# A ninth embedding table looked up by one-hot products, a new order of TensorE's work, and VectorE's subtraction in two halves

## The diff under test

Field 1 (1250 rows) joins the tables looked up by one-hot products, as the ninth and last. It has ten chunks: VectorE makes seven of its one-hot matrices, ScalarE three, and TensorE does 20 products. Its rows are gathered no more: 68 indirect DMAs and 17 banks (t0 to t16) are left. The two early turns come after lookups 6 and 7. `ORDER` is new; at its end, `a2/2 a2/3` stand ahead of `g15`, and `b2` ahead of `d3`. Last, for every table, VectorE's subtraction is done in two halves, the first ahead of its last two comparisons. The buffers are now one each rather than slices of one, sized for the table that needs the most.

```diff
@@ -36,16 +36,19 @@
 N_FIELDS = len(VOCAB)
 N = N_FIELDS + 1
 NJ = N - 1
-LOOKUP_ROWS = 1000
-LOOKED_UP = [f for f in range(N_FIELDS) if VOCAB[f] == LOOKUP_ROWS][:8]
+LOOKED_UP = [f for rows, n in ((1000, 8), (1250, 1)) for f in [f for f in range(N_FIELDS) if VOCAB[f] == rows][:n]]
 K = len(LOOKED_UP)
 GATHERED = [f for f in range(N_FIELDS) if f not in LOOKED_UP]
 G = len(GATHERED)
 SLOTS = [0] + [f + 1 for f in LOOKED_UP + GATHERED]
-VC = 8
-VP = LOOKUP_ROWS // VC
+VP = 125
+VCS = [VOCAB[f] // VP for f in LOOKED_UP]
+VC_ACT = [2 if vc == 8 else 3 for vc in VCS]
+VC_DVE = [vc - a for vc, a in zip(VCS, VC_ACT)]
+KINDS = sorted(set(VCS))
+ROW_AT = [sum(KINDS[:KINDS.index(vc)]) for vc in VCS]
+ROW_COLS = sum(KINDS)
 LOADS = 3
-VC_ACT = 2
 ID_ROWS, ID_RUN, ID_PITCH = 3, 172, 174
 IDS = ID_ROWS * ID_RUN
 
...
@@ -105,12 +108,12 @@
 
 
 ORDER = """
-t0 t1 t2 t3 t4 g0 g1 t5 t6 g2 t7 g3 g4 t8 g5 t9 g6 t10 g7 a0/0 a0/1 a0/2 a0/3 t11 b0 g8 a1/0 g9 t12 a1/1 a1/2 a1/3 t13 g10 g11 t14 g12 t15 c0 g13 b1 t16 a2/0 g14 a2/1 c1 t17 g15 a2/2 a2/3 d3 b2 a3/0 a3/1 a3/2 e3/0 a3/3 e3/1 e3/2 e3/3
+t0 t1 t2 t3 t4 g0 g1 t5 g2 t6 t7 g3 g4 g5 g6 t8 t9 g7 g8 t10 a0/0 a0/1 g9 t11 a0/2 a0/3 t12 g10 a1/0 g11 a1/1 a1/2 t13 b0 g12 a1/3 c0 t14 g13 b1 a2/0 t15 a2/1 g14 a2/2 a2/3 t16 c1 g15 b2 d3 a3/0 a3/1 a3/2 e3/0 a3/3 e3/1 e3/2 e3/3
 """
 STEPS = {"d": "dense", "t": "turn", "g": "gram", "a": "layer1", "b": "layer2", "c": "layer3", "e": "layer2_last"}
 
 SCHEDULE = [(STEPS[x[0]], *map(int, x[1:].split("/")), 0)[:3] for x in ORDER.split()]
-EARLY_TURNS = (5, 6)
+EARLY_TURNS = (6, 7)
 WD_AFTER = 9
 
 
...
@@ -141,17 +144,17 @@
         w3_sb = sb("w3_sb", [128, M2])
         b1_sb = sb("b1_sb", [128, M1])
         b2_sb = sb("b2_sb", [128, M2])
-        row_sb = sb("row_sb", [VP, 2 * VC])
+        row_sb = sb("row_sb", [VP, 2 * ROW_COLS])
         with ExitStack() as lookups:
             def early(name, shape, dt=F32):
                 return lookups.enter_context(nc.sbuf_tensor(name, shape, dt))
 
             bid = early("bid", [128, LOADS, ID_ROWS, ID_PITCH], I32)
-            tab = early("tab", [VP, LOADS, VC, D])
-            away = early("away", [VP, VC_ACT, IDS])
-            hi = early("hi", [VP, 2, VC, D], F32R)
-            lo = early("lo", [VP, 2, VC, D], F32R)
-            hot = early("hot", [VP, 2, VC, IDS], F32R)
+            tab = [early(f"tab{i}", [VP, max(VCS[i::LOADS]), D]) for i in range(LOADS)]
+            away = early("away", [VP, max(VC_ACT), IDS])
+            hi = [early(f"hi{i}", [VP, max(VCS[i::2]), D], F32R) for i in range(2)]
+            lo = [early(f"lo{i}", [VP, max(VCS[i::2]), D], F32R) for i in range(2)]
+            hot = [early(f"hot{i}", [VP, max(VCS[i::2]), IDS], F32R) for i in range(2)]
 
         stage = sb("stage", [N, 2, MOVED, TILE])
         h1 = sb("h1", [128, 2, M1, TILE])
...
@@ -215,14 +218,14 @@
             def lookup_loads(k):
                 b = k % LOADS
                 if k >= LOADS:
-                    sp.wait_ge(hot_v, (VC - VC_ACT) * (k - LOADS + 1))
-                    sp.wait_ge(away_ready, VC_ACT * (k - LOADS + 1))
-                    sp.wait_ge(lo_ready, k - LOADS + 1)
+                    sp.wait_ge(hot_v, sum(VC_DVE[:k - LOADS + 1]))
+                    sp.wait_ge(away_ready, sum(VC_ACT[:k - LOADS + 1]))
+                    sp.wait_ge(lo_ready, 2 * (k - LOADS + 1))
                 sp.dma_start(bid[:, b].rearrange("p r i -> p (r i)"),
                              lookup_ids[k:k + 1, :].broadcast_to((128, ID_ROWS * ID_PITCH))).then_inc(s_bid[b], 16)
-                src = tables[k].rearrange("(p c) d -> p c d", c=VC)
+                src = tables[k].rearrange("(p c) d -> p c d", c=VCS[k])
                 for p0, p1 in ((0, VP // 16 * 16), (VP // 16 * 16, VP)):
-                    sp.dma_start(tab[p0:p1, b], src[p0:p1]).then_inc(s_tab[b], 16)
+                    sp.dma_start(tab[b][p0:p1, 0:VCS[k]], src[p0:p1]).then_inc(s_tab[b], 16)
 
             sp.dma_start(idx_parts[:], idx).then_inc(s_idx, 16)
             for k in range(K):
...
@@ -292,7 +295,7 @@
 
             act.wait_ge(s_idx, 16)
             for i, sign in enumerate((1.0, -1.0)):
-                nc.scalar.activation(row_sb[:, i * VC:(i + 1) * VC], idx_parts[0:VP, 2 * GATHERS:], ACT.Copy,
+                nc.scalar.activation(row_sb[:, i * ROW_COLS:(i + 1) * ROW_COLS], idx_parts[0:VP, 2 * GATHERS:], ACT.Copy,
                                      scale=sign).then_inc(row_ready, 1)
 
             def split(k):
...
@@ -300,9 +303,9 @@
                 act.wait_ge(s_tab[k % LOADS], 32 * (k // LOADS + 1))
                 if k >= 2:
                     act.wait_ge(looked_up, k - 1)
-                halves = 2 if k == 0 else 1
-                for c in range(0, VC, VC // halves):
-                    copy(hi[:, k % 2, c:c + VC // halves], tab[:, k % LOADS, c:c + VC // halves])\
+                part = VCS[k] // 2 if k == 0 else VCS[k]
+                for c in range(0, VCS[k], part):
+                    copy(hi[k % 2][:, c:c + part], tab[k % LOADS][:, c:c + part])\
                         .then_inc(hi_ready, 1)
 
             act.wait_ge(row_ready, 2)
...
@@ -312,13 +315,14 @@
                     act.wait_ge(s_bid[k % LOADS], 16 * (k // LOADS + 1))
                     if k >= 1:
                         act.wait_ge(hot_a, k)
-                    c0 = VC - VC_ACT
-                    for c in range(c0, VC):
+                    c0 = VC_DVE[k]
+                    for c in range(c0, VCS[k]):
+                        at = ROW_COLS + ROW_AT[k] + c
                         nc.scalar.activation(away[:, c - c0, :], bid[0:VP, k % LOADS, :, 0:ID_RUN], ACT.Abs,
-                                             bias=row_sb[:, VC + c:VC + c + 1]).then_inc(away_ready, 1)
+                                             bias=row_sb[:, at:at + 1]).then_inc(away_ready, 1)
                     split(k)
-                    act.wait_ge(away_ready, VC_ACT * (k + 1))
-                    nc.scalar.activation(hot[:, k % 2, c0:VC, :], away[:, 0:VC - c0, :], ACT.Relu,
+                    act.wait_ge(away_ready, sum(VC_ACT[:k + 1]))
+                    nc.scalar.activation(hot[k % 2][:, c0:VCS[k], :], away[:, 0:VC_ACT[k], :], ACT.Relu,
                                          bias=1.0, scale=-1.0).then_inc(hot_a, 1)
                 if k == K:
                     copy_turned(act, copy, 1)
...
@@ -359,17 +363,24 @@
             dve.wait_ge(s_idx, 16)
             nc.vector.tensor_tensor(idx_sb[:], idx_parts[:, 0:GATHERS], idx_parts[:, GATHERS:2 * GATHERS], ALU.add)\
                 .then_inc(idx_ready, 1)
+            def less(k, c0, c1):
+
+                dve.wait_ge(hi_ready, k + 2)
+                nc.vector.tensor_tensor(lo[k % 2][:, c0:c1], tab[k % LOADS][:, c0:c1], hi[k % 2][:, c0:c1].bitcast(F32),
+                                        ALU.subtract).then_inc(lo_ready, 1)
+
             dve.wait_ge(row_ready, 1)
             for k in range(K):
                 dve.wait_ge(s_bid[k % LOADS], 16 * (k // LOADS + 1))
                 if k >= 2:
                     dve.wait_ge(looked_up, k - 1)
-                for c in range(VC - VC_ACT):
-                    nc.vector.tensor_scalar(hot[:, k % 2, c, :], bid[0:VP, k % LOADS, :, 0:ID_RUN], row_sb[:, c:c + 1], None,
+                for c in range(VC_DVE[k]):
+                    at = ROW_AT[k] + c
+                    if c == VC_DVE[k] - 2:
+                        less(k, 0, VCS[k] // 2)
+                    nc.vector.tensor_scalar(hot[k % 2][:, c, :], bid[0:VP, k % LOADS, :, 0:ID_RUN], row_sb[:, at:at + 1], None,
                                             ALU.is_equal).then_inc(hot_v, 1)
-                dve.wait_ge(hi_ready, k + 2)
-                nc.vector.tensor_tensor(lo[:, k % 2], tab[:, k % LOADS], hi[:, k % 2].bitcast(F32), ALU.subtract)\
-                    .then_inc(lo_ready, 1)
+                less(k, VCS[k] // 2, VCS[k])
 
             def relu2(t):
                 dve.wait_ge(l2_ready, t + 1)
...
@@ -507,19 +518,20 @@
                 if k >= 2:
                     pe.wait_ge(lookup_copied, k - 1)
                 pe.wait_ge(hi_ready, k + 2 if k else 1)
-                for c in range(VC):
-                    if k == 0 and c == VC // 2:
+                for c in range(VCS[k]):
+                    if k == 0 and c == VCS[0] // 2:
                         pe.wait_ge(hi_ready, 2)
-                    if c < VC - VC_ACT:
-                        pe.wait_ge(hot_v, (VC - VC_ACT) * k + c + 1)
-                    elif c == VC - VC_ACT:
+                    if c < VC_DVE[k]:
+                        pe.wait_ge(hot_v, sum(VC_DVE[:k]) + c + 1)
+                    elif c == VC_DVE[k]:
                         pe.wait_ge(hot_a, k + 1)
-                    nc.tensor.matmul(ps_mlp[:, k % 2, :], hi[:, k % 2, c, :], hot[:, k % 2, c, 0:BATCH],
+                    nc.tensor.matmul(ps_mlp[:, k % 2, :], hi[k % 2][:, c, :], hot[k % 2][:, c, 0:BATCH],
```

(13 more changed lines are left out.)

## What the kernel has to compute

```python
e = jnp.stack([tbl_f[ids[:, f]] for f in range(26)], axis=1)
combined = jnp.concatenate([dense[:, None, :], e], axis=1)          # 512 x 27 x 128
inter = jnp.einsum('bnd,bmd->bnm', combined, combined)[:, triu_i, triu_j]
h = jnp.concatenate([dense, inter, dense], axis=1)                  # 512 x 607
h = jnp.maximum(h @ W_top1 + b_top1, 0.0)                           # 512 wide
h = jnp.maximum(h @ W_top2 + b_top2, 0.0)                           # 256 wide
y = h @ W_top3
```

## Where the time went without the edit

| | |
|---|---|
| median of 3 runs | 114.11 us (113.44 to 114.56) |
| the profiled execution's own time | 113.32 us |
| its span in the trace | 111.5 us |
| mean granted TensorE clock | 0.969 |
| last lookup product ends | 48.9 us into the span |
| last bank's last transpose | 96.70 us |
| last group of pair products (g15) starts | 97.73 us |

### Profiler output for the unedited kernel

One profiled execution on the slowest core, in us unless ns is written; L12 is line 12 of the kernel. 1 busy time (PEld: TensorE's weight loads), 2 busy tenths in 40 slices (PEclk: granted clock), 3 DMA queues, 4 the chain that ended last, 5 costly groups with the idle time before them and its releaser, 6 DMA issues.

```text
span 111.5 us, 3400 instructions
## 1 busy us (share of the span) xinstructions
PE 86.4 (77%) x1432; PEld 67.5 (61%) x1432; DVE 67.7 (61%) x146; ACT 60.5 (54%) x131; POOL 71.5 (64%) x79
## 2 busy tenths in 40 slices
PE   0009989898898989889759699889624997797992
PEld 0007846555564748468647598689514696487991
DVE  0089999999999999942557592223092184062321
ACT  5069898969779696341484376120680280166110
POOL 0767777777777777777777777777767776013000
PEclk9999999999999999999999999999995589999999
DMA  2889999997779996212122222222222212001000
GB/s 60 218 244 241 251 326 244 267 216 205 216 181 207 289 408 219 65 35 63 49 53 77 58 65 69 54 56 65 54 56 68 67 52 53 24 6 23 0 0 1
DMA packets 6740, 13.67 MB, mean 123 GB/s; under 512 B 2493, under 2 KB 2909, under 8 KB 6726
## 3 DMA queue, kind: packets, MB, share of 16 engines
q1 hardware_dynamic: 4326, 8.73, 28.3%
q0 software_dynamic: 2400, 4.74, 16.7%
HBM read 13.20 MB, written 0.00 MB: 118 GB/s over the span
## 4 chain that ended last, share of the span: by engine, by line
POOL 62%; issue 20%; PE 8%; DMA 4%; DVE 3%; ACT 1%
POOL rows L250 62%; DMA rows<-store,idx_sb 3%; PE ps_gram L461 2%; DMA idx_parts<-idx 2%; PE ps_mlp L484 2%; PE ps_turn L494 2%; DVE folded L284 1%; PE ps_gram L457 1%; PE ps_mlp L572 1%; PE ps_gram L451 1%; DVE stage L273 1%; ACT fields_t L290 1%; DVE y L415 0%; PE ps_turn L433 0%; DVE idx_sb L360 0%
## 5 line engine op out<-in xcount | busy, mean ns | idle before, releaser
L250 POOL DMA_INDIRECT rows<-store,idx_sb x72 | 69.7, 968 | 24.4 <-issue 21.6
L368 DVE TENSOR_SCALAR hot<-bid,row_sb 125x516 fp32r<-125x516 int32 x48 | 32.3, 750 | 3.1 <-DMA bid<-lookup_ids 3.1
L517 PE MATMUL ps_mlp<-hot,hi 125*128 125x512 f32 x64 | 21.2, 449 | 10.2 <-ACT hi L290 8.5
L517 PEld LDWEIGHTS ps_mlp<-hot,hi 125*128 125x128 f32 x64 | 12.3, 204 | 17.1 <-ACT hi L290 8.5
L451 PE MATMUL ps_gram<-fields_t 128*27 128x26 f32 x1024 | 14.6, 196 | 7.1 <-issue 3.2
L451 PEld LDWEIGHTS ps_gram<-fields_t 128*27 128x27 f32 x1024 | 12.1, 109 | 10.5 <-issue 7.7
L521 PE MATMUL ps_mlp<-hot,lo 125*128 125x512 f32 x64 | 16.9, 405 | 1.2 <-DVE lo L371 1.2
L521 PEld LDWEIGHTS ps_mlp<-hot,lo 125*128 125x128 f32 x64 | 11.5, 188 | 6.4 <-DVE lo L371 4.2
L273 DVE COPY stage<-ps_gram 27x224 f32<-27x224 f32 x16 | 6.1, 380 | 14.8 <-PE ps_gram L451 14.6
L290 ACT ACTIVATE fields_t<-ps_mlp 128x512 f32<-128x512 f32 x8 | 9.7, 1218 | 8.7 <-PE ps_mlp L521 8.7
L433 PE MATMUL ps_turn<-ident,rows 128*128 128x128 f32 x72 | 11.7, 288 | 2.9 <-DMA rows<-store,idx_sb 2.4
(11 more groups left out here) (33 smaller groups left out, 58.9 us busy)
## 6 DMA issues: line engine op xcount, KB each, us to landing
tab<-tbl SPq DMA_DIRECT2D x8, 448.0 KB
bid<-lookup_ids SPq DMA_DIRECT2D x8, 261.0 KB, 4.8
rows<-store,idx_sb POOLq DMA_INDIRECT x72, 4.8
w_folded_sb<-w_folded SPq DMA_DIRECT2D x1, 768.0 KB
w_sb<-w SPq DMA_DIRECT2D x1, 512.0 KB, 8.4
tab<-tbl SPq DMA_DIRECT2D x8, 52.0 KB
dense_sb<-dense_t SPq DMA_DIRECT2D x1, 256.0 KB
wd<-w_dense_a SPq DMA_DIRECT2D x1, 256.0 KB
```

The costliest lines, as they stand in the source:

```text
L250: pool.indirect_dma_start(out=rows[:, m, :], out_offset=None, in_=store[:, :], in_offset=bass.IndirectOffsetOnAxis(ap=idx_sb[:, m:m + 1], ...
L368: nc.vector.tensor_scalar(hot[:, k % 2, c, :], bid[0:VP, k % LOADS, :, 0:ID_RUN], row_sb[:, c:c + 1], None, ALU.is_equal).then_inc(hot_v, 1)
L517: nc.tensor.matmul(ps_mlp[:, k % 2, :], hi[:, k % 2, c, :], hot[:, k % 2, c, 0:BATCH], start=(c == 0), stop=False)
```

## Expected

It took VectorE's lookups, then TensorE's backlog, late waits for gathers and turn copies, and a 13.8 us tail as bounds. Terms: -0.5 (g15 earlier) - 1.6 (tail) = -2.1 us, so 112.0 us, between 110.3 and 113.8.

## On the chip

Slower: a run takes 3.0% more time than it did.

The changed kernel took 117.37 us (median of four runs, 117.08 to 119.68), the one before 113.85 us beside it. The ratio is 1.030, with a 95% interval of 1.024 to 1.036. The forecast was 112.0 us, between 110.3 and 113.8.

A forecast was written before the change was run, and what follows sets the result against it.

The forecast's parts named there:

- VectorE bounds the lookups: Until about 50 us: six comparisons and a subtraction per table leave VectorE no idle time past the first ids.
- the ninth table delays the pair products by 6.2 us: Lookups: seven more comparisons (0.67 us each) and a longer subtraction (1.5 us) on VectorE make TensorE start 6.2 us later.
- halving the subtraction would pay for itself: Lookups: nine more subtractions' overhead, perhaps 0.5 us, is paid back by fewer products behind the last one.
- the payback: End of lookups: fewer products behind the last subtraction make up for perhaps 0.5 us of overhead.
- the gathers' 5.1 us: Gathers end 5.1 us earlier, so the last bank would let g15 start near 92.7 us instead of 97.7.
- TensorE would go through the backlog in 40.2 us: Before g15: TensorE starts 6.2 us later, yet g15 starts at about 97.2 us, 0.5 us earlier.
- the 6.2 us of idle time: TensorE's backlog: 6.2 us of idle time closes, 4.1 of them in 80 to 90 us.
- 36.4 + 1.9 - 1.1 - 1.3: Ahead of g15: a2/2, a2/3 add 1.9 us; one bank less to turn saves 1.1, the clock dip going 1.3.
- 1.6 us were forecast: Tail: with b2 ahead of d3, d3 and the last layer 1 start about 1.6 us earlier, if fold DMAs have landed.
- its strongest rival: At 80 to 90 us turn copies keep TensorE idle, g15 3 us later, 116 us; slower by over 1%: 0.09.

The follow-up runs named there:

- head alone: Nine tables, whole subtraction, old order with the new order's steps up to a0/0, against the ninth table alone (114.64 us): 114.92 us (113.15 to 115.86).
- tail alone: Nine tables, whole subtraction, old order but a2/2 and a2/3 ahead of g15, b2 ahead of d3: 115.03 us, ratio 1.002 (0.996 to 1.008).

## Review

### Why the prediction was wrong

**The outcome, and its cause.** The kernel went from 113.85 to 117.37 us because of the new order of TensorE's work, not because of the ninth table. With the ninth table alone (old order, whole subtraction) it took 114.64 us, ratio 1.000 (0.994 to 1.006); with the whole new order on top of that 118.04 us, ratio 1.039 (1.030 to 1.048). The halves alone, on eight tables, made 1.004 (0.9995 to 1.008). About half of the order's cost lies in the middle of the order, where pair products stand too close behind the turns that feed them: with the old middle put back the kernel took 115.84 us, ratio 1.019 (1.006 to 1.032). The other half is not taken apart.

Below, g0 is the first and g15 the last group of pair products, and a0/0 is the first layer product. The head runs from g0 to a0/0, the middle from a0/0 to g15, the tail from g15 to the end.

**That VectorE bounds the lookups and that the ninth table delays the pair products by 6.2 us** was right. Counted from TensorE's first lookup product, g0 starts 42.3 us later before and 48.2 to 48.9 us later in the kernels with nine tables and the whole subtraction, 5.9 to 6.6 us more.

**That halving the subtraction would pay for itself** was wrong in sign on g0, which starts 1.0 to 1.8 us later with halves. Most of it is VectorE's own. Its step per table grows from 5.08 to 5.15 us, 0.6 us over nine tables, and in the first table the first half waits for ScalarE's `hi`, for 1.15 us in the changed kernel's trace and 0.3 to 0.5 in others. In nine-table traces VectorE's last subtraction ends 45.2 us behind the first lookup product with halves and 43.7 to 44.4 without. From there to g0 it is 4.7 us with halves and 4.5 without, so the payback, fewer products behind the last subtraction, did not come. The first half pushes the last two comparisons back, and TensorE needs those for its `hi` products before it gets to any `lo`. The changed kernel's last lookup:

```profile
51.22 1.40 PE L528 MATMUL ps_mlp<-hot,hi 125*128 125x512 f32 x5
53.48 0.49 PE L528 MATMUL ps_mlp<-hot,hi 125*128 125x512 f32 x1 [0.86 <-DVE hot L381]
54.13 1.20 PE L528 MATMUL ps_mlp<-hot,hi 125*128 125x512 f32 x4 [0.16 <-DVE hot L381]
55.17 2.49 PE L533 MATMUL ps_mlp<-hot,lo 125*128 125x512 f32 x10
```

TensorE waits 0.86 us for a comparison and then has 14 products left behind it. With the subtraction whole, in the same order of TensorE's work, the waits are short, but one of them is for the subtraction:

```profile
49.58 1.48 PE L526 MATMUL ps_mlp<-hot,hi 125*128 125x512 f32 x5
51.22 0.50 PE L526 MATMUL ps_mlp<-hot,hi 125*128 125x512 f32 x1 [0.16 <-DVE hot L379]
51.88 1.19 PE L526 MATMUL ps_mlp<-hot,hi 125*128 125x512 f32 x4 [0.16 <-DVE hot L379]
53.28 2.57 PE L531 MATMUL ps_mlp<-hot,lo 125*128 125x512 f32 x10 [0.21 <-DVE lo L369]
```

None of this is clear at the end: in the old order it was 114.91 us with halves and 114.64 without, in the new one 117.37 with halves and 118.04 without.

**That the gathers' 5.1 us would be worth little because TensorE has a backlog** was right. After the change none of its waits is for a gather.

**That TensorE would go through the backlog in 40.2 us (from g0 at 57.0 us to g15 at 97.2), because the idle time of before, the clock dip (the stretch at TensorE's lower granted clock) included, would simply close**, is the step that failed. It took 44.7 us in the changed kernel's trace, and 44.7 again in a trace of the kernel with the whole subtraction and the new order. Of the 6.2 us of idle time 4.7 did close: between g0 and g15 TensorE was idle for 10.6 us before and 5.9 after, 1.5 short of the forecast. The larger part of the miss is busy time. I took TensorE's work as a sum of busy times, which any order leaves alike. Busy time before was 36.4 us, so by the forecast's terms it should have become 36.4 + 1.9 - 1.1 - 1.3 = 35.9 us, and it was 38.8: the clock dip did not go but came some ten microseconds earlier, and the same work took longer. The order that was kept from before did the backlog in 39.9 us without a2/2 and a2/3, and in 41.8 us with them, so the estimate was 1.6 us short even there, and the new order added another 2.9. The tail was mis-sized too: 1.6 us were forecast and 0.5 came, from 13.8 to 13.3 us.

**Where the head loses time.** Each group of pair products is 64 matmuls of 26 columns, each with its own weight load. In the changed kernel g3 to g6 stand in one run of 256. TensorE's timeline from g0 on (start, length, operation and count, idle before):

```profile
59.54 1.82 PE L462 MATMUL ps_gram<-fields_t 128*27 128x26 f32 x128
...
64.82 1.50 PE L462 MATMUL ps_gram<-fields_t 128*27 128x26 f32 x96
67.37 2.30 PE L462 MATMUL ps_gram<-fields_t 128*27 128x26 f32 x89 [1.05 <-issue]
70.08 0.27 PE L462 MATMUL ps_gram<-fields_t 128*27 128x26 f32 x5 [0.41 <-issue]
70.78 0.27 PE L462 MATMUL ps_gram<-fields_t 128*27 128x26 f32 x4 [0.43 <-issue]
...
73.54 1.97 PE L444 MATMUL ps_turn<-ident,rows 128*128 128x128 f32 x8
75.51 2.06 PE L462 MATMUL ps_gram<-fields_t 128*27 128x26 f32 x128
```

The run of 256 takes 8.7 us, 34 ns for each matmul, in places four or five at a time with gaps of about 0.4 us that end at no event of another engine. The same stretch cut in two (TensorE on the pair products alone; the second row counts again those still under way at the cut):

```profile
64.82:65.07 0.25, 0.25 (x33) 1.00 0.24 66
65.07:73.54 8.47, 5.56 (x250) 0.86 0.26 66
```

The first 33 go in a quarter of a microsecond, under 8 ns each, then the engine is idle a third of the time. A queue in front of the engine, full after a stretch of longer instructions and then refilled more slowly than it drains, would look like this. By the Trainium skill, "Advanced Engine Details and Errata", Engine Queue Depths, TensorE's queue holds 64 entries (with a remark that tiling complicates it), which is 32 matmuls with their loads; the 33 of the trace agree. By the Trainium skill, "Runtime: NRT & Kernel Launch", Instruction fetch mechanics, the sequencer hands on an instruction in about 20 cycles; at its 1.2 GHz (the Trainium skill, "Advanced Engine Details and Errata", Clock Domains) an estimate is 17 ns for an instruction and 33 for a matmul with its load. That is close to the 34, but the trace does not bear it out as the limit: g0 and g1, the first row above, are 128 such matmuls in 1.82 us, and g7 and g8, the last, 128 in 2.06 us even at the lower clock, 14 and 16 ns each. The 34 ns are an average over bursts and gaps, so it is the gaps that have to be explained.

One thing that the gaps go with is the fetching of instructions. By the Trainium skill, "Runtime: NRT & Kernel Launch", Instruction fetch mechanics, they are fetched in blocks of 16 KiB; the trace agrees, as the profile's instruction row has 11 packets and 0.18 MB:

```profile
q8 instruction: 11, 0.18, 0.6%
```

In the changed kernel's trace such packets land at 61.98, 65.77 and 69.86 us, and gaps begin at 62.4, 66.3 and 69.7; in the trace of before they land at 53.49, 57.24 and 61.38, and gaps begin at 54.3, 57.2 and 61.8. No run tested this. It holds in both orders, so it does not set them apart by itself.

The order of before puts four transposes (0.66 us) between most groups of this stretch, and has eight groups ahead of a0/0 and not nine (a group takes some 0.9 us):

```profile
58.71 0.30 PE L451 MATMUL ps_gram<-fields_t 128*27 128x26 f32 x12 [1.53 <-issue]
58.94 0.65 PE L433 MATMUL ps_turn<-ident,rows 128*128 128x128 f32 x4
59.53 1.21 PE L451 MATMUL ps_gram<-fields_t 128*27 128x26 f32 x64
60.67 0.66 PE L433 MATMUL ps_turn<-ident,rows 128*128 128x128 f32 x4
...
64.55 0.46 PE L457 MATMUL ps_mlp<-dense_sb,wd 128*128 128x128 f32 x2
```

It gets there in 13.7 us, and it has such gaps as well (1.53 us in the first row), only fewer. The heads compared (us; "at the lower clock" is from the granted clock, whose two levels are 1.2 and 2.4 GHz):

| kernel | head | TensorE busy | idle | at the lower clock |
|---|---|---|---|---|
| before | 13.7 | 10.4 | 3.3 | 0 |
| nine tables, halves, old order | 13.7 | 11.2 | 2.5 | 3.4 |
| nine tables, halves, new order (the change) | 18.7 | 14.6 | 4.1 | 6.8 |
| the same with g3 to g6 parted by t8 and t9 | 16.5 | 12.8 | 3.7 | 0 |

Against the old order on nine tables the new head is 5.0 us longer: 0.9 is g8, 1.6 is idle time, and 2.5 is busy time, with 6.8 us at the lower clock in place of 3.4. The clock fell at 71.2 us, after a microsecond in which TensorE was busy for 0.49 us, so behind the first gaps and not ahead of them. With the run of four parted the clock never fell and the kernel took 116.58 us, ratio 1.018 (1.002 to 1.035), which is not clear of the change's 1.030. Of the 2.2 us that its head won, 1.8 are busy time and 0.4 idle time. So that run shows what the dip costs rather than what a run of small matmuls costs, and the head is still 2.8 us longer than the old one, 0.9 of them for g8.

**Where the middle and the tail lose time.** The head's loss alone did no harm: with nine tables, the whole subtraction and the new head, but the old middle and tail, the kernel took 114.92 us. Its head took 17.6 us and its middle 23.9 in place of 25.9 to 26.2: g8 was already done, and TensorE no longer waited 1.0 us for the folds of tile 1. That the head does harm when the later steps have no such slack is a reading; no run has the new middle behind the old head. In the new middle g13 stands right behind the turn of the bank that it needs (t14), g14 and g15 one short step behind theirs (t15, t16), and g9 two steps behind t10. From the kernel with the whole subtraction and the new order:

```profile
78.14 0.59 PE L460 MATMUL ps_gram<-fields_t 128*27 128x26 f32 x46 [0.61 <-DVE fields_t L262]
...
91.95 0.66 PE L442 MATMUL ps_turn<-ident,rows 128*128 128x128 f32 x4
93.47 0.74 PE L460 MATMUL ps_gram<-fields_t 128*27 128x26 f32 x64 [0.86 <-DVE fields_t L262]
```

The first row is g9, which waits 0.61 us for a copy of a turned bank; the last two are t14 and g13, which waits 0.86 us for the copy of the bank turned just before it. The prediction named this as its strongest rival, that the turn copies would keep TensorE idle, and in part it came true. With the old middle put back under the new head and tail, t14 and g13 read:

```profile
87.56 0.65 PE L442 MATMUL ps_turn<-ident,rows 128*128 128x128 f32 x4
...
91.43 0.91 PE L460 MATMUL ps_gram<-fields_t 128*27 128x26 f32 x64 [0.29 <-DVE fields_t L262]
```

There g12, t15 and c0 lie in between, and the wait is 0.29 us. That kernel took 115.84 us against 118.04. In its trace waits for copies of turned banks between g0 and g15 are 0.3 us in place of 1.7, and the middle takes 25.4 us in place of 26.9. Its head, with the same steps, takes 1.0 us less as well, with 3.4 us at the lower clock in place of 6.8; whether that follows from the edit is not shown. In the tail a2/2 and a2/3 used to fill the wait for g15's copies and folds. From the start of g15 to that of the last layer 1 behind it were 6.1 us; the changed kernel needs 5.6, of which it waits 1.7. Moving 1.7 us of work ahead of g15 bought 0.5 us: the folds set the rest. So a2/2 and a2/3 were nearly free where they stood.

**What stays open.** By the medians the parts do not add up: head alone and tail alone cost at most 0.3% over the ninth table alone, together 1.9%. The intervals leave room for both readings (together 1.006 to 1.032, tail alone 0.996 to 1.008, none for the head). The traces put 1.7 us of a2 and about 3 us of head into one chain that has few waits left to absorb them, but no run took the two apart further. And g0's delay by the halves, over 1 us in the same chain, does not show at the end. What makes the gaps in the runs of small matmuls is not shown: no run changed the number of instructions at fixed work. With one and the same head three traces of nine-table kernels show 13.7, 14.2 and 15.6 us, so there is some chance in it.

### What to carry to other kernels

Idle time at the end of a backlog closes only if the work in front of it keeps its pace; when an order is changed, sum each stretch by the wall time that a trace shows for such a run of instructions, gaps and clock included, and not by busy time. Keep a step between a producer and its consumer: with the old middle back, 115.84 us in place of 118.04. Whether many small matmuls in a row should be kept mixed with larger ones is not settled here, as the run that parted them also lost the clock dip. Work that stands in the shadow of a fixed wait (here copies and folds behind the last group) costs little there: 1.7 us of it moved ahead of the last producer won 0.5 us behind it.

### What the runs showed of the hardware

- 256 matmuls of 26 columns, each with a weight load, took 8.7 us in one run (34 ns each), while 64 of them behind a longer stretch took 0.74 us (12 ns each) and the first 33 of a run 0.25 us.
- The same 128 matmuls took 1.82 us in one place (14 ns each) and 2.06 in another of the same trace, at the lower clock (16 ns each), so 34 ns is no floor.
- TensorE's clock fell to its lower level (1.2 of 2.4 GHz) for 6.8 us in the changed kernel's trace, after a microsecond with 0.49 us busy; in the 10 us around it the mean was 0.66 and TensorE 8.80 us busy. In the trace with the four groups parted it never fell, although gaps of much the same length stood there. TensorE's busy time in the head was 14.6 us with the dip and 12.8 without.
- A VectorE subtraction of 125x512 took 0.68 us and one of 125x1024 1.23 us: two halves cost some 0.14 us more than one whole by their own time, but the step per table grew by 0.07 us only (5.08 to 5.15).
